# Two attentions of head width 8: 64-row matmuls in pairs, padded keys from memory, whole 512-column value steps

**Profiler page.** The page is one execution under the profiler, slowest core; times in us unless marked ns, Lnnn a source line. Parts: engine busy times, 40 slices in busy tenths (PEclk is TensorE's granted clock), DMA queues, the critical chain, the costliest instruction groups (busy, mean ns, idle before and its releaser), DMA issues.

```text
span 600.5 us, 8753 instructions
## 1 busy us (share of the span) xinstructions
PE 544.4 (91%) x3111; PEld 203.1 (34%) x3112; DVE 361.2 (60%) x610; ACT 329.7 (55%) x449; POOL 159.9 (27%) x116
## 2 busy tenths in 40 slices
PE   5879999989999677999999797899999999999997
PEld 3644444424333312222222232233333333332233
DVE  4576677522752587888880327677777777774121
ACT  3235555655512606666767366577666766775244
POOL 9300000202000000000011121765566466646210
PEclk9889999999999959999999999999999999999999
DMA  6730100000000030000000000000000000000001
GB/s 193 222 117 25 37 20 21 6 1 1 0 0 0 11 131 31 26 20 20 20 20 1 13 1 5 10 14 1 15 13 1 14 14 1 2 0 1 0 2 35
DMA packets 16148, 16.00 MB, mean 27 GB/s; under 512 B 1747, under 2 KB 14852, under 8 KB 16116
## 3 DMA queue, kind: packets, MB, share of 16 engines
q1 hardware_dynamic: 13508, 10.26, 5.5%
q0 software_dynamic: 1120, 3.61, 2.0%
q10 hardware_dynamic: 1488, 1.70, 0.9%
HBM read 10.91 MB, written 3.67 MB: 24 GB/s over the span
## 4 chain that ended last, share of the span: by engine, by line
PE 69%; DVE 10%; DMA 9%; ACT 5%; SPq 4%; issue 2%; DVEq 0%; ACTq 0%; another core or an unknown queue 0%
PE ps L1237 10%; DMA q_max<-split 8%; PE ps L1218 7%; PE ps L681 6%; DVE neg_max L734 5%; PE ps L668 5%; PE ps L642 5%; PE ps L1146 4%; PE ps L501 3%; PE ps L1187 3%; PE ps L1287 2%; PE ps L496 2%; PE ps L976 2%; PE ps L1226 2%; PE ps L961 2%
## 5 line engine op out<-in xcount | busy, mean ns | idle before, releaser
L734 DVE TENSOR_REDUCE neg_max<-ps 128x1 f32<-128x512 f32 (+3 forms) x256 | 136.9, 584 | 20.8 <-PE ps L645 13.0
L750 ACT ACTIVATE big<-ps 128x1024 f32<-128x1024 f32 (+2 forms) x128 | 106.9, 864 | 63.5 <-PE ps L671 32.5
L642 PE MATMUL ps<-k_head,q_max 96*128 96x512 f16 (+3 forms) x256 | 85.7, 368 | 19.0 <-DVE neg_max L734 9.6
L1385 DVE TENSOR_REDUCE neg_max<-ps 128x2 bf16<-128x1024 f32 x64 | 78.5, 1229 | 32.3 <-PE ps L1187 32.3
L1317 ACT ACTIVATE big<-ps 128x1024 f32<-128x1024 f32 x64 | 65.4, 1023 | 27.6 <-PE ps L1226 25.4
L1426 POOL TENSOR_TENSOR hid<-hid,big 128x1024 f32<-128x1024 f32 x32 | 75.3, 2354 | 8.4 <-ACT big L1317 6.1
L800 POOL COPY v_pad<-v_all 128x128 f32 (+1 forms) x16 | 4.6, 292 | 261.0 <-PE ps L681 188.1
L1237 PE MATMUL ps<-big,w_ada 128*64 128x512 f32 x256 | 69.0, 617 | 1.0 <-DVE big L1396 1.0
L668 PE MATMUL ps<-q_exp,k_head 128*128 128x512 f16 (+3 forms) x256 | 68.2, 344 | 1.6 <-ACT big L750 1.3
L1426 POOL TENSOR_TENSOR hid<-big 128x1024 f32<-128x1024 f32 x16 | 42.1, 2630 | 68.4 <-ACT big L1317 68.4
L681 PE MATMUL ps<-big,v_pad 128*32 128x512 f32 (+3 forms) x512 | 56.7, 523 | 0.3 <-ACT big L750 0.3
(11 more groups left out here) (214 smaller groups left out, 842.7 us busy)
## 6 DMA issues: line engine op xcount, KB each, us to landing
w_pair<-in_L_cond_W_qkv SPq DMA_DIRECT2D x8, 192.0 KB, 2.8
q_exp<-split SPq DMA_DIRECT2D x14, 96.0 KB
k_stack<-split SPq DMA_DIRECT2D x12, 96.0 KB
q_max<-split SPq DMA_DIRECT2D x12, 96.0 KB
split<-q_hi SPq DMA_DIRECT2D x8, 128.0 KB, 1.8
split<-k_hi SPq DMA_DIRECT2D x8, 128.0 KB, 1.8
w_up<-in_L_cond_W POOLq DMA_DIRECT2D x3, 256.0 KB, 4.7
w_down<-in_L_cond_W POOLq DMA_DIRECT2D x3, 256.0 KB, 5.8
```

The lines of the kernel that those rows point to most:

```text
L642: last = nc.tensor.matmul(dst, q_max[:, s, t * P:(t + 1) * P], k_head[0:96, s, j, 0:seen[t]], start=True, stop=not causal)
L734: nc.vector.tensor_reduce(neg_max[:, s, t, DH * j:DH * j + 1], ps[:, max_bank(n, first), 0:seen[t]], AX_X, ALU.max, negate=True).then_inc( ...
L750: nc.scalar.activation(probs[:, s, j, at:at + n], src, ACT.Exp, scale=scale).then_inc(exp_done, 1)
L1385: nc.vector.tensor_reduce(neg_max3[:, u % 2, t, :, 0], ps[:, bank:bank + 2, :], AX_X, ALU.max, negate=True).then_inc(max3_taken, 1)
```

**Old kernel.**

| | before |
|---|---|
| median of 3 runs | 605.08 us |
| profiled execution, own time | 602.29 us |
| span of the profile | 600.5 us |
| TensorE (PE) busy | 544.4 us, 91% |
| VectorE (DVE) busy | 361.2 us, 60% |
| ScalarE (ACT) busy | 329.7 us, 55% |
| GpSimd (POOL) busy | 159.9 us, 27% |
| chain that ended last, PE / DVE / DMA | 69% / 10% / 9% |

**Task.**

```python
xm = modulate(layernorm(x), shift, scale)      # from silu(cond_1024) @ W + b
q, k, v = heads(xm @ Wq + bq), heads(xm @ Wk + bk), heads(xm @ Wv + bv)   # 16 heads of 8
scores = einsum('bhqd,bhkd->bhqk', q, k) * scale
scores = where(causal, scores, -inf)           # layer 0 only
y = einsum('bhqk,bhkd->bqhd', softmax(scores), v)
x = x + gate * (y @ Wo + bo)
```

**Change tried.** Both attentions are rewritten as one class. The stacked rows now lie in memory as 32 rows per head (high, rest, high and a pad, eight each), and a group's four heads fill 128 rows. The keys come as padded copies (`k_pad`, three groups deep): in copy `e` only the heads of that parity have keys and the others are zero, so one 64-row matmul with rows 0 to 63 and one with rows 64 to 127 give the scores of two heads; each goes to its own PSUM bank. The queries of all groups have their own place (`q_st`). The mask multiplication of the keys on VectorE is gone, except in the first group, whose stack is projected directly with replicated weights (`pe_direct`) and doesn't go through memory. The maximum is added to the query rows with one 512-column matmul and four more (`pe_turn`). The exponential takes two heads at a time. In layer 0 the mask on the probabilities is now a selection on GpSimd (`pool_mask`), and the scores have three batches instead of four. In layer 2 the value products have 512 columns and stand in every second slot of `pe_group`. `pe_first` and `pe_last` are the same steps for the first and the last group; some modulation matmuls, constants and the issue of the bulk weights are moved. In layer 3 only names of tiles and a scale move.

```diff
+        sel0 = sb("sel0", [P, GH, 4, DH])
+        w_rep = sb("w_rep", [P, 2, 2, GH, 4, DH])
+        pad_rows = hid[:, 0, 1, :].bitcast(F16).rearrange("p (i t) -> p i t", i=2)
+        q_st = sb("q_st", [P, NGRP, T], F16)
+        k_dir = sb("k_dir", [P, T], F16)
+        split0 = sq[:, 0, :].bitcast(F16).rearrange("p (i t) -> p i t", i=2)
+        neg_max = sb("neg_max", [P, 2, KT, P], BF16)
+        k_pad = sb("k_pad", [P, 3, 2, T], F16)
+        stacked = {layer: nc.dram_tensor(f"stacked{layer}", (2, NB, H, 4, DH, T), F16, kind="Internal").ap()
...
-        k_stack = sb("k_stack", [P, 2, T], F16)
-        q_max = sb("q_max", [96, 2, T], F16)
-        k_head = sb("k_head", [P, 2, GH, T], F16)
-        scratch = {layer: nc.dram_tensor(f"split{layer}", (2, 3, NB * P, T), F16, kind="Internal").ap()
...
+        def replicate_pool(layer, wq, wk):
+            for i, w in enumerate((wq, wk)):
+                for part in range(3):
+                    nc.gpsimd.tensor_copy(w_rep[:, layer, i, :, part, :],
+                                          w.rearrange("p (j d) -> p j d", d=DH)).then_inc(rep_made, 1)
...
+            pool.wait_ge(w_first, 32)
+            replicate_pool(0, w_qkv0[:, 0:GH * DH], w_qkv0[:, D:D + GH * DH])
+            nc.gpsimd.memset(KPAD_PIECES[3], 0.0).then_inc(k_zeroed, 1)
+            pool.wait_ge(const_first, 1)
             for dst, src in weights:
                 pool.dma_start(dst, src).then_inc(w_bulk, 16)
...
+            def pe_direct(self, pe):
+                pe.wait_ge(ln_out, self.norm.count(0))
+                pe.wait_ge(rep_made, 6 * self.n + 6)
+                for i in range(2):
+                    nc.tensor.matmul(ps[:, i, :], w_rep[:, self.n, i, :, :, :].rearrange("p j q d -> p (j q d)"), xm[:, 0, :],
+                                     start=True, stop=True).then_inc(self.dir_ps.sem, 1)
...
+            def act_direct(self, act):
+                act.wait_ge(rep_ready, 6)
+                if self.n:
+                    act.wait_ge(mods_done, 6)
+                for i in range(2):
+                    act.wait_ge(*self.dir_ps.at(i + 1))
+                    nc.scalar.activation(split0[:, i, :], ps[:, i, :], ACT.Identity, scale=part_col[:, i:i + 1],
+                                         bias=rep_cb[:, self.n, i:i + 1]).then_inc(self.dir_hi.sem, 1)
...
+            def dve_direct(self, dve):
+                for i, st in enumerate((q_st[:, 0, :], k_dir[:, :])):
+                    dve.wait_ge(*self.dir_hi.at(i + 1))
+                    nc.vector.scalar_tensor_tensor(out=st, in0=ps[:, i, :], scalar=rep_b[:, self.n, i:i + 1],
+                                                   in1=split0[:, i, :], op0=ALU.add,
+                                                   op1=ALU.subtract).then_inc((self.dir_ready, self.dir_keys)[i].sem, 1)
+                dve.wait_ge(*self.dir_keys.at(1))
+                for e in range(2):
+                    nc.vector.tensor_scalar(k_pad[:, 0, e, :], k_dir[:, :], headmask[:, e:e + 1], None,
+                                            ALU.mult).then_inc(self.dir_ready.sem, 1)
...
+            def sp_store(self, sp, b):
+                for i, parts in enumerate(((q_hi, q_lo, q_hi), (k_hi, k_hi, k_lo))):
+                    sp.wait_ge(*self.hi_ready.at(2 * b + i + 1))
+                    sp.wait_ge(*self.lo_ready.at(2 * b + i + 1))
+                    for part, tile in enumerate(parts):
+                        sp.dma_start(stacked[self.layer][i, b, :, part, :, :], tile[:, b, :]).then_inc(self.stored[b].sem, 16)
...
+                self.width = [T - P * k for k in range(KT)] if causal else [T] * KT
+                self.start = [sum(self.width[:k]) for k in range(KT)]
+                self.seen = [P * (t + 1) for t in range(KT)] if causal else [T] * KT
+                self.batches = [(0,), (1,), (2, 3)] if causal else [(0,), (1,), (2,), (3,)]
+                self.ne = len(self.batches)
+                self.slots = 2 * self.ne
...
+                self.ring = [("turn", 0)]
+                for i in range(NGRP):
+                    self.ring += [("score", self.slots * i + s) for s in range(self.slots)]
+                    if i + 1 < NGRP:
+                        self.ring[-1:-1] = [("turn", i + 1)]
...
+            def bank(self, kind, n):
+                return 2 + 2 * (self.ring.index((kind, n)) % 2)
+            def wait_bank(self, pe, kind, n):
+                at = self.ring.index((kind, n))
+                if at < 2:
+                    pe.wait_ge(*self.proj.lo_ready.at(2 * at + 2))
+                else:
+                    before, m = self.ring[at - 2]
+                    pe.wait_ge(*(self.max_in if before == "turn" else self.exp_done).at(m + 1))
...
+            def max_bank(self, m, h):
+                return (0, 1, 6)[(2 * m + h) % 3]
+            def pe_max(self, pe, i, n):
+                e, t, m = n // KT, n % KT, 2 * KT * i + n
+                if i == 0 and t == 0:
+                    pe.wait_ge(*self.proj.dir_ready.at(e + 2))
+                elif n == 0:
+                    pe.wait_ge(*self.k_loaded[i % 3].at(16 * GH * ((i - 1) // 3 + 1 if i % 3 else i // 3)))
+                    if i in (1, 2, NG, NG + 1):
+                        pe.wait_ge(*self.q_loaded[(1, 2, NG, NG + 1).index(i)].at(16))
+                if m == 1:
+                    pe.wait_ge(*self.proj.v_ready.at(1))
+                if m:
+                    pe.wait_ge(*self.max_taken.at(2 * m - 1))
+                for h in range(2):
+                    rows = slice(DW * h, DW * (h + 1))
+                    last = nc.tensor.matmul(ps[:, self.max_bank(m, h), 0:self.seen[t]], q_st[rows, i, t * P:(t + 1) * P],
+                                            k_pad[rows, i % 3, e, 0:self.seen[t]], start=True, stop=not self.causal)
+                if self.causal:
+                    for h in range(2):
+                        last = nc.tensor.matmul(ps[:, self.max_bank(m, h), t * P:(t + 1) * P], ident16[:, :], mask_q[:, :],
+                                                start=False, stop=True)
+                last.then_inc(self.max_ps.sem, 1)
+            def pe_turn(self, pe, i):
+                bank = self.bank("turn", i)
+                self.wait_bank(pe, "turn", i)
+                pe.wait_ge(*self.max_taken.at(16 * i + 16))
+                nc.tensor.matmul(ps[:, bank, :], ident16[:, :], q_st[:, i, :], start=True, stop=False)
+                for t in range(KT):
+                    last = nc.tensor.matmul(ps[:, bank, t * P:(t + 1) * P], neg_max[:, i % 2, t, :], ident_max[:, :],
+                                            start=False, stop=(t == KT - 1))
+                last.then_inc(self.max_turned.sem, 1)
+            def pe_scores(self, pe, i, s):
+                e, g = self.slot_order(i)[s]
+                m = i * self.slots + s
+                if s == 0:
+                    pe.wait_ge(*self.max_in.at(i + 1))
+                self.wait_bank(pe, "score", m)
+                bank = self.bank("score", m)
+                for k in self.batches[g]:
+                    off = self.start[k] - self.start[self.batches[g][0]]
+                    for h in range(2):
+                        rows = slice(DW * h, DW * (h + 1))
+                        last = nc.tensor.matmul(ps[:, bank + h, off:off + self.width[k]], k_pad[rows, i % 3, e, k * P:(k + 1) * P],
+                                                q_exp[rows, i % 2, T - self.width[k]:T], start=True, stop=True)
+                last.then_inc(self.score_ps.sem, 1)
+            def pe_values(self, pe, i, k, parts=1, part=0):
+                if k == 0 and part == 0:
+                    pe.wait_ge(*self.v_made.at(i + 1))
+                    if i:
+                        pe.wait_ge(*self.out_free.at(i))
+                done = self.slots if i < NGRP - 1 else 2 * min(k + 1, self.ne)
+                pe.wait_ge(*(self.masked if self.causal else self.exp_done).at(self.slots * i + done))
+                n = self.width[k] // parts
+                for j in range(GH):
+                    last = nc.tensor.matmul(ps[VW * j:VW * (j + 1), 7, T - self.width[k] + part * n:T - self.width[k] + (part + 1) * n],
+                                            v_pad[:, i % 2, k, j, :],
+                                            probs[:, i % 2, j, self.start[k] + part * n:self.start[k] + (part + 1) * n],
+                                            start=(k == 0), stop=(k == KT - 1 and part == parts - 1))
+                if k == KT - 1 and part == parts - 1:
+                    last.then_inc(self.pv_done.sem, 1)
...
+            def pe_group(self, pe, i):
+                if self.causal:
+                    after = (0, 0, 0, 1, 1, 0)
+                    value = ((0, 1, 0), None, (1, 1, 0), (2, 1, 0), (3, 1, 0), None)
+                else:
+                    after = (0,) * 8
+                    value = tuple((s // 2, 1, 0) if s % 2 == 0 else None for s in range(8))
```

(158 more changed lines are left out.)

556 lines of the change are left out of this document (239 added, 317 removed).

**Outcome.** The edit cost 1.5% of the run time.

The changed kernel takes 614.75 us (median of 4, 613.1 to 618.79), beside 606.0 us for the kernel before (median of 4, 604.7 to 607.89). The ratio is 1.0152, with a 95% interval of 1.0093 to 1.021: it is 0.9 to 2.1% slower, where faster was forecast, and lies above the stated range.

The account below looks back on a forecast made before the run. TensorE was taken to set the pace in both width-8 attentions, with VectorE the limit after the change. From 605 us, minus 12, 15 and 1 gave 577, put at 579 us for key-load delays; range 562 to 597, chance of faster 0.90.

Parts of the forecast that it names:

- 64-row matmuls run beside each other: Maxima and scores of layers 0 and 2: 0.39 us per pair against 0.33 us each single, so little more than half TensorE's cost.
- VectorE keeps its maxima and loses the keys: Both attentions: 136.9 us of row maxima stay on VectorE, 21.2 us of masked key copies, 13% of its work, go.
- VectorE then becomes the limit: Layers 0 and 2: 9.6 and 10.8 us of VectorE work, with gaps 12.5 and 12.7 us, per 15 us of before.
- 75 and 100 us of steady work: Steady stretches of layers 0 and 2, over which the faster pace was to save 12 and 15 us.
- The first groups: Start of the attentions: 5 us gained without copies and with a partly hidden load, 4 given back for the second group's stack.
- The feared delay of key loads: Delays in the key loads, for which the forecast was raised from 577 to 579 us.
- The way to the other side: Chain from maxima to values closes within each group and starves VectorE: groups 12 (layer 0), 13 us (layer 2), 612 us; slower 0.05.

**Why the prediction was wrong.**

The main cause of the slower time is the place of the first value step of each group in TensorE's order. It stands right behind the first scores and waits for the last exponential of the group before, which ScalarE makes only behind a cast and a copy, and in layer 0 for GpSimd's selection after that. The next maxima stand behind it. In layer 0 TensorE idles 1.64 us there and VectorE 2.7 to 3.9 us, in layer 2 1.02 and 1.63 us. With only the value steps moved one slot later the kernel took 594.48 us, 0.9869 of the kernel before, where the change as it is gave 614.75 us and 1.0152.

These 20 us (17 by the ratios) have two parts. With idle matmuls in layer 0 that kept TensorE at full clock in the steady groups, and the maxima still behind the value step, the kernel took 604.45 us: about 10 us are the half clock, which fell from 58.0 to 13.7 us in layer 0 and in the changed kernel follows five of TensorE's six waits. From there to 594.48 us it is about 10 us more (7 by the ratios), the held-back maxima themselves: 12.1 against 10.8 us per group of layer 0, and 12.4 against 11.3 in layer 2. This explains why the kernel is slower than before. It doesn't explain all that is missing from the 579 us: with the value steps moved some 15 us are still missing, and the points on the steady work and on the first groups say where they lie.

Point by point:

- That 64-row matmuls run beside each other, 0.39 us a pair, was right: the maxima fell from 85.7 to 52.6 us of TensorE's time, 0.41 us a pair. Where the two of a pair were made apart, 60 such matmuls had 16.4 us of busy time in a stretch of layer 2 at full clock, where 58 in pairs had 11.3.
- That VectorE keeps its maxima and loses the keys was right: 137.9 us of maxima after 136.9.
- That VectorE then becomes the limit, with 12.5 and 12.7 us for each 15 us of before, is the step that failed. It allows VectorE 12.5 - 9.6 = 2.9 and 12.7 - 10.8 = 1.9 us of gaps per 15, some 27 us over the 75 and 100 us of steady work; its idle time ahead of the maxima was 67.0 us, and 43.8 with the value steps moved. Applied to the groups of before it gives 11.4 x 12.5 / 15 = 9.5 us in layer 0 and 13.4 x 12.7 / 15 = 11.3 us in layer 2. Measured were 13.5 and 12.4 us. The prediction named the value steps and the selection as sources of gaps and priced them by a guess, without following what stands in front of the last exponential. With the value steps moved, layer 2 has the 11.3 us that were forecast, and layer 0 10.8 us.
- The clock was left out of the sum, at nothing and without a reason. It was 1.00 through both steady stretches before, and half for 58.0 us of layer 0 in the changed kernel, where TensorE has less work and waits in each group.
- The saving was taken over 75 and 100 us of steady work, 12 and 15 us. Even with the value steps moved only the middle of a stage gained: from the first maximum of group 3 to that of group 7, counted from 0, layer 2 fell from 53.6 to 45.2 us and layer 0 from 45.5 to 43.2 us. The groups ahead of it and the end of the stage gained 1.2 us together in layer 2 and lost 9.4 us in layer 0.
- The first groups were to gain about 1 us net. In layer 0 the first maximum came 2.7 us earlier (25.3 instead of 28.0 us), but the first two groups took 24.9 instead of 18.2 us. This stays with the value steps moved (23.5 us), and added matmuls there made no faster kernel; its cause wasn't isolated. Layer 2 too begins at half clock, for 27.3 us after 13.5 before; what that costs wasn't tried. The feared delay of key loads isn't in the chain.
- The way to the other side that was named, a loop through scores, exponential and selection in which VectorE starves at the turn and at value steps, with 612 us, was in part what happened: VectorE starves there. That its 612 us are near the 614.75 measured is luck. Its groups of 12 us in layer 0 and 13 in layer 2 are 0.6 us more and 0.4 less than before, which over eight groups each gives about 607 us; measured were 13.5 and 12.4 us, and some 10 us of the time are the half clock, which it doesn't have.

Layer 2, where the whole 512-column value steps stand, is not where the kernel became slower: that stage is 3.8 us shorter than before, though 15 were forecast. Whether half steps would do better was not tried.

**What to carry to other kernels.**

When a change takes work off the engine that sets the pace, write down, for each wait in an in-order queue, what the engine it waits for does first; a step that waits for the end of one group belongs behind the work that feeds the next. One slot was worth some 20 us of 615 here. And don't price a thinned TensorE at the clock of the profile before: the same wait cost about 10 us directly and about 10 us by the clock. Count as steady only the groups that are: here the gain came in the middle of a stage, and its start and end took it back in layer 0.

**What was not expected of the hardware.**

Added work made a kernel faster: 128-column matmuls whose results nothing reads took 614.75 us to 604.45 us, because the granted clock in 60 to 115 us went from 0.84 to 1.00. In the other direction, the kernel in which the two maxima of a pair are made apart stayed at half clock from 29 to 169 us while the profile has TensorE busy for 53.09 of 55 us (60 to 115 us); there a busy TensorE did not get its clock back. The Trainium skill, in "TensorE: Matmul & The Clock Gate", section "What's actually happening", says that activity releases the throttle. The idle matmuls agree with that (0.84 to 1.00); the stretch at half clock shows no release in 140 us. Why was not isolated.
